# Eight-core attention and expert kernel: five homes for the residual rows, another order of the weight gathers

## Chip, cores and metric

The kernel runs on the 8 cores of one Trainium2 chip. One program serves all cores; each core owns half of the rows of one of four batch items. The metric is the device time in microseconds of the slowest core, as the median over runs. Rows of the trace below are of core 3 unless they say another; it is the slowest core of the profiled execution.

## The reference, cut to what matters

Per batch item (T = 4096 rows, D = 1024), with H = 16 heads, q and k features of 16, v features of 64:

```python
q, k, v = x @ Wq.T, x @ Wk.T, x @ Wv.T          # per head 16, 16, 64
qf, kf  = feature_map(q), feature_map(k)        # layernorm over 16, then the outer product: 256 features
o       = causal_linear_attention(qf, kf, v)    # state 256 x 64 per head, divided by the running sum z
x1      = layernorm(x + o @ Wo.T)
sel     = argmax(gelu(x1[:, -1] @ Wp1 + bp1) @ Wp2 + bp2)     # one of 8 experts per batch item
h       = gelu(x1 @ W1[sel] + b1[sel])          # 1024 -> 2048
r       = h @ W2[sel] + b2[sel]                 # 2048 -> 1024
out     = layernorm(x1 + 0.3 * (r @ Wo2 + bo))
```

The residual rows x that are added to `o @ Wo.T` are the subject here: in the program they are the input `xres`, 2048 rows per core, read in chunks of 128 rows (512 KB in float32).

## The kernel before, in words

A core works in three stages. **Projections**: 32 chunks of 128 rows (16 of the other half, 16 of its own) are projected, and the attention state is summed up. For each of the 16 own chunks (NO = 16) the running state is stored in `pre[j]`, 1300 bfloat16 per partition, side by side in the buffer PRE (`pre[i] = PRE[:, 1300 i : 1300 (i+1)]`). **Attention** over the 16 own chunks, about 212 to 403 us. **Expert**: four blocks of 512 rows go through W1, W2 and Wo2 of the chosen expert, from about 402 us to the end, TensorE nearly without a gap.

*The attention loop.* Every engine runs its own written-out order over i = 0..15. TensorE in iteration i does `output(i, 0)`, the transposes `kq(i+2)`, `output(i, 1)`, two scores of chunk i+1, half of the output projection `wo(i-1, 0)` (line 527), `oT(i)`, `qfT(i+1)`, two more scores, and `wo(i-1, 1)`. VectorE in iteration i begins with `residual(i-2)` (line 1087): it waits until `wo(i-2)` has been computed and until chunk i-2 of `xres` has landed, and adds the product from PSUM to the residual rows in place. Only then come the two `divide`s of chunk i, the feature products, and `var1(i-2)` (bn_stats, lines 1093 and 1094). `output(i, 1)` on TensorE writes the PSUM pair that `residual(i-2)` reads, so it waits for that addition (line 498 is the first matmul behind the wait). ScalarE's `norm1(i-3)` (line 802) in iteration i reads the residual buffer and writes x1 over `vx[i-3]`; semaphore `x1` counts these.

*The homes of the residual rows.* `xr` is three buffers of 4 KB per partition, chunk i in `xr[i % 3]`. SyncE's queue issues the loads in order (line 336). For i >= 3 it first waits for `x1 >= i - 2`, that is for norm1 of chunk i-3, which frees the buffer. Between the loads of chunks 7 and 8 stand `transposes(0)` (line 317): four DMA transposes of x1 chunks 0 to 3 into X1T, the right-hand side of the first expert block. The broadcast load of `bo` stands before load 6. The queue is strictly in order: what waits holds up all behind it.

*The gathers.* GpSimd in iteration i does the masks of chunk i+1 and `even_odd(i+3)`, and after some iterations issues weight loads on its own DMA queue: biases and the first half of W1 after iteration 4, the second half after 6 (line 249, 4 MB each in float32, converted to bfloat16 on the way), the four quarters of W2 (line 256, 2 MB each) after 9, 10, 11 and 13, both halves of Wo2 (lines 287 and 288, 2 MB each) after 14. W2 lands in PRE, over stored states that TensorE has used up: quarter f covers PRE columns 4096 f to 4096 (f+1), and `load_w2(f)` waits for the `output` of the last chunk whose state lies there. Wo2 lands over `xn`, and waits for the `kq` transposes that read it.

*The change-over.* After the loop TensorE runs `hidden(0, 0)`, `hidden(0, 1)` (line 646; they need both halves of W1 and `transposes(0)`), then `wo(15)`, then the rest of block 0: 14 more `hidden`, then line 671, which needs all four quarters of W2. ScalarE computes four gelus (line 870), then std1 and norm1 of chunks 14 and 15, then the further gelus. There are four PSUM banks between `hidden` and gelu.

```python
                if i >= 3:
                    eng.wait_ge(s["x1"], i - 2)
                if i == 8:
                    eng.wait_ge(s["t_ps"], T_AT["rt", 1] + 1)
                    transposes(0)
                eng.dma_start(xr[i % 3], d["xres"][128 * i:128 * (i + 1), :]).then_inc(s["xr%d" % (i % 3)], 16)
```

Of the kernel before, what the change touches and what calls it, by code (L numbers as in the profile page):

```python
# [6 lines left out]
F32 = mybir.dt.float32  # L7
BF16 = mybir.dt.bfloat16
I32 = mybir.dt.int32
AF = mybir.ActivationFunctionType  # L10
# [10 lines left out]
NO = 16  # L21
# [10 lines left out]
C_SC, C_ME, C_MO, C_OMM, C_EPS, C_EPS4 = 0, 1, 2, 4, 5, 6  # L32
C_M8, C_GB, C_XL, C_WP2, C_BP1, C_BP2, C_M, C_B1, C_B2 = 8, 268, 300, 308, 316, 317, 325, 326, 342
C_E8, C_ONE, C_N = 350, 358, 486


T_ORDER = [("kq", 0), ("qfT", 0), ("qfT", 1), ("rt", 0)]
# [7 lines left out]
T_AT = {u: n for n, u in enumerate(T_ORDER)}  # L45
# [13 lines left out]
def p_o(i, half):  # L59
    return half if i == 0 else 3 * i + 1 + half  # L60
# [15 lines left out]
def g_r(st, dt):  # L76
# [3 lines left out]
SEMS = ("iota setup cst wo wo2_0 wo2_1 qf_last one wkc wqc qk_ps v_ps st_ps sq var std cr v kf pre pre8 stot "  # L80
        "sfree qf8 eo eoz xlb t_ps t s_ps s p_ps p qf mask var1 std1 rstd1 x1 wp rt1 rt2 rt3 rt4 rt5 idx bias "
        "w2 g_ps g bo xb var2 std2 rstd2 y st0 st1 m0 wk0 wk1 wq0 wq1 wq2 wq3 wv0 wv1 wv2 wv3 "
        "x0 x1b x2 x3 x4 x5 xr0 xr1 xr2 w1 xt ph yh").split()


def build_nc():
    nc = bass.Bass("TRN2", target_bir_lowering=False)
    d = {}
# [10 lines left out]
    with ExitStack() as stack:  # L99
# [19 lines left out]
        st = en(nc.sbuf_tensor("st", [128, 128], F32))  # L119
# [45 lines left out]
        att = [ATT[:, 2048 * i:2048 * (i + 1)] for i in range(2)]  # L165
        BO = WP[:, 16384:18432].bitcast(F32)
        xr = [XR[:, 1024 * i:1024 * (i + 1)] for i in range(3)]
        kT = [KQ[:, 896 * i:896 * i + 256] for i in range(2)]
        qeo = [KQ[:, 896 * i + 256:896 * i + 768] for i in range(2)]
        qf8T = [KQ[:, 896 * i + 768:896 * i + 896] for i in range(2)]  # L170
# [23 lines left out]
        @blk.gpsimd  # L194
        def _(eng):
            eng.iota(iod, pattern=[[1, 128]], base=0, channel_multiplier=-1)
            eng.iota(io[:, 0:16], pattern=[[-32, 4], [-8, 4]], base=0, channel_multiplier=1)
            eng.iota(io[:, 16:18], pattern=[[1, 2]], base=0, channel_multiplier=2)
            eng.iota(io[:, 24:28], pattern=[[1, 4]], base=0, channel_multiplier=4)
            eng.iota(io[:, 40:48], pattern=[[1, 8]], base=8, channel_multiplier=0).then_inc(s["iota"], 1)  # L200

            def load_x(ci):
                if ci >= NX:
                    eng.wait_ge(s["v_ps"], 2 * (ci - NX) + 2)
                src = d["xo"][ci] if ci < NO else d["xw"][ci - NO]
                eng.dma_start(xt[ci % NX], src).then_inc(xsem[ci % NX], 16)

            def own_rows(j):

                eng.wait_ge(s["pre"], j + 1)  # L210
                if j == 0:
                    eng.wait_ge(s["setup"], 1)
                eng.tensor_tensor(pre[j][:, 1040:1300], pre[j][:, 1040:1300], mask8, ALU.mult).then_inc(s["pre8"], 1)

            eng.memset(XN[:, 10752:11776], 0.0).then_inc(s["eoz"], 1)
            load_x(0)
            for j in range(4):
                eng.dma_start(WP[:, 4096 + 2048 * j:4096 + 2048 * (j + 1)],
                              d["wv"][:, 2048 * j:2048 * (j + 1)]).then_inc(s["wv%d" % j], 16)
                if j == 1:  # L220
                    load_x(1)
            for ci in range(2, 2 * NO):
                load_x(ci)
                if ci == NO:
                    eng.dma_start(WO[:], d["wo"]).then_inc(s["wo"], 16)
                if ci >= NO + NX + 1:
                    own_rows(ci - NO - NX - 1)
            def even_odd(i):

                x4 = xe[i % 2].rearrange("p (b a g f) -> p b a g f", a=2, g=8, f=16)  # L230
                q4 = xn[i][:, 0:256].rearrange("p (b g f) -> p b g f", g=8, f=16)
                if i >= 2:
                    eng.wait_ge(s["t_ps"], T_AT["kq", i - 2] + 1)
                else:
                    eng.wait_ge(s["kf"], NO + i + 1)
                for a in range(2):
                    ins = eng.tensor_copy(x4[:, :, a, a::2, :], q4[:, :, a::2, :])
                ins.then_inc(s["eo"], 1)

            def masks(i, u0):  # L240
                for u in (u0, u0 + 1):
                    eng.wait_ge(s["s"], 4 * i + u + 1)
                    a4 = att[i % 2][:, 512 * u:512 * (u + 1)]
                    eng.affine_select(a4, a4, pattern=[[0, 4], [1, 128]], compare_op=ALU.is_ge, fill=0.0,  # L244
                                      base=0, channel_multiplier=-1).then_inc(s["mask"], 1)

            def load_w1(k):

                eng.indirect_dma_start(W1E[:, 8192 * k:8192 * (k + 1)], None, d["W1"],
                                       bass.IndirectOffsetOnAxis(ap=idx[:, k:k + 1], axis=0)).then_inc(s["w1"], 16)  # L250

            def load_w2(f):


                eng.wait_ge(s["p_ps"], p_o((4096 * (f + 1) - 1) // 1300, 1) + 1)
                eng.indirect_dma_start(W2E[:, 4096 * f:4096 * (f + 1)], None, d["W2"],
                                       bass.IndirectOffsetOnAxis(ap=idx[:, 8 + f:9 + f], axis=0)).then_inc(s["w2"], 16)

            for j in range(NO - NX - 1, NO - 2):
                own_rows(j)  # L260
            eng.wait_ge(s["eoz"], 1)
            even_odd(0)
            even_odd(1)
            own_rows(NO - 2)
            own_rows(NO - 1)
            masks(0, 0)
            masks(0, 2)
            even_odd(2)
            for i in range(NO):
                if i + 1 < NO:  # L270
                    masks(i + 1, 0)
                    masks(i + 1, 2)
                if i + 3 < NO:
                    even_odd(i + 3)
                if i == 4:
                    eng.wait_ge(s["idx"], 1)
                    eng.indirect_dma_start(CF[:, C_B1:C_B1 + 16], None, d["b1"],
                                           bass.IndirectOffsetOnAxis(ap=idx[:, 24:25], axis=0)).then_inc(s["bias"], 16)
                    eng.indirect_dma_start(CF[:, C_B2:C_B2 + 8], None, d["b2"],
                                           bass.IndirectOffsetOnAxis(ap=idx[:, 24:25], axis=0)).then_inc(s["bias"], 16)  # L280
                if i in (4, 6):
                    load_w1((i - 4) // 2)
                if i in (9, 10, 11, 13):
                    load_w2((9, 10, 11, 13).index(i))
                if i == 14:
                    eng.wait_ge(s["t_ps"], T_AT["kq", 10] + 1)
                    eng.dma_start(WO2[:, 0:4096], d["wo2"][:, 0:4096]).then_inc(s["wo2_0"], 16)
                    eng.dma_start(WO2[:, 4096:8192], d["wo2"][:, 4096:8192]).then_inc(s["wo2_1"], 16)
            eng.wait_ge(s["bo"], 1)

            eng.wait_ge(s["t_ps"], T_AT["qfT", 2 * NO - 1] + 1)
            eng.wait_ge(s["p_ps"], p_o(NO - 1, 1) + 1)

            eng.wait_ge(s["x1"], NO)
            for i in range(NO):
                if i >= 4 and i % 4 == 0:
                    eng.wait_ge(s["var2"], i)
                eng.tensor_tensor(xb[i % 4], vx[i][:, 0:1024], BO, ALU.add).then_inc(s["xb"], 1)  # L298

        @blk.sync  # L300
        def _(eng):
# [20 lines left out]
            for i in range(NO):  # L322
                if i == 2:

                    eng.wait_ge(s["t_ps"], T_AT["rt", 0] + 1)
                if i == 6:

                    eng.wait_ge(s["t_ps"], T_AT["rt", 5] + 1)
                    eng.dma_start(BO, d["bo"].broadcast_to([128, D])).then_inc(s["m0"], 16)
                if i >= 3:  # L330
                    eng.wait_ge(s["x1"], i - 2)
                if i == 8:

                    eng.wait_ge(s["t_ps"], T_AT["rt", 1] + 1)
                    transposes(0)
                eng.dma_start(xr[i % 3], d["xres"][128 * i:128 * (i + 1), :]).then_inc(s["xr%d" % (i % 3)], 16)

            def store(i):
                eng.wait_ge(s["y"], i + 1)
# [350 lines left out]
        def _(eng):  # L690
# [107 lines left out]
            def norm1(i):  # L798

                o = 8 * (i % 2)  # L800
                eng.wait_ge(s["rstd1"], i + 1)
                eng.activation(vx[i][:, 0:1024], xr[i % 3], AF.Identity, bias=st[:, o + 4:o + 5],
                               scale=st[:, o + 3:o + 4]).then_inc(s["x1"], 1)

            def router(n):
# [90 lines left out]
        def _(eng):  # L896
# [184 lines left out]
            def residual(i):  # L1081

                n = p_wo(i)
                y = xr[i % 3]
                eng.wait_ge(s["p_ps"], n + 1)
                eng.wait_ge(s["xr%d" % (i % 3)], 16 * (i // 3 + 1))
                eng.tensor_tensor(y, y, pp[n % 2][:], ALU.add).then_inc(s["p"], 1)  # L1087

            def var1(i):

                o = 8 * (i % 2)
                y = xr[i % 3]
                eng.bn_stats(st[:, 16:22], y[:, 0:512])
                eng.bn_stats(st[:, 22:28], y[:, 512:1024])
                eng.drain()
# [207 lines left out]
```

## Time and profile before

| | us |
|---|---|
| median of 3 runs | 689.03 |
| lowest, highest | 688.8, 689.77 |
| the profiled execution, its own time | 692.75 |
| its span (core 3, the slowest) | 691.2 |
| its fastest core (core 0), span | 668.9 |
| TensorE busy | 618.4 (89%) |
| VectorE busy | 335.6 (49%) |
| ScalarE busy | 305.6 (44%) |
| GpSimd busy | 139.4 (20%) |

The profiled execution takes 692.75 us, 1.55 us more than the span from the first to the last instruction of its slowest core. The spans of the eight cores lie 22 us apart. A profile's "idle before, releaser" names the last thing that an engine waited for; idle time of an engine that is not the bottleneck costs nothing by itself.

### The profile page before, as it was taken

What the parts mean: (1) busy time and instruction counts of PE and PEld (TensorE: products, weight loads), DVE (VectorE), ACT (ScalarE), POOL (GpSimd) and SP (SyncE); (2) the same over time, 40 slices, a digit from 0 to 9 for tenths busy, and PEclk for the clock granted to TensorE, in tenths of its full rate; (3) what the DMA queues carried; (4) which work ended last, traced back from release to release, by engine and by line L of the source; (5) the groups of instructions that cost most, each with busy time, mean ns of one, the idle gap of its engine ahead of it and who ended that gap; (6) DMA issues with size and microseconds to landing.
All of it is one profiled execution on the core that took longest, in us unless ns stands there. A gap on an engine that the chain in (4) does not pass through costs nothing.

```text
span 691.2 us, 12517 instructions; the slowest of 8 cores (668.9 to 691.2 us)
## 1 busy us (share of the span) xinstructions
PE 618.4 (89%) x4283; PEld 317.3 (46%) x4283; DVE 335.6 (49%) x774; ACT 305.6 (44%) x474; POOL 139.4 (20%) x185
## 2 busy tenths in 40 slices
PE   1899999999997987766787699999999999999995
PEld 0456555445555654433454344444444444444442
DVE  5477877989996467755776440006000600060006
ACT  0333336455566366654575546215322532253224
POOL 4001101212124234432443304002200220022000
PEclk9999999999996699997899899999999999999998
DMA  9943593312002000881954740302030203020003
GB/s 160 180 74 47 77 154 45 49 24 40 14 28 97 2 2 31 156 197 47 183 110 106 160 115 1 62 0 93 1 61 1 122 1 62 1 122 1 1 0 153
DMA packets 29550, 48.05 MB, mean 70 GB/s; under 512 B 18464, under 2 KB 18480, under 8 KB 28336
## 3 DMA queue, kind: packets, MB, share of 16 engines
q0 software_dynamic: 6544, 23.08, 20.7%
q1 hardware_dynamic: 22944, 24.15, 12.2%
q8 instruction: 37, 0.61, 0.3%
q14 instruction: 25, 0.20, 0.1%
HBM read 57.71 MB, written 8.39 MB: 96 GB/s over the span
## 4 chain that ended last, share of the span: by engine, by line
PE 72%; DMA 8%; DVE 7%; ACT 4%; DVEq 3%; issue 3%; SPq 1%; POOL 1%; another core or an unknown queue 0%; ACTq 0%; POOLq 0%
PE p L671 16%; PE p L646 16%; PE p L403 13%; PE p L683 7%; DMA xr<-xres 6%; PE p L371 6%; PE p L527 5%; DMA wproj<-xo 2%; PE p L418 2%; DVE xr L1087 2%; ACT qfT L774 1%; SPq L317 1%; PE p L479 1%; PE p L421 1%; DVEq L961 1%
## 5 line engine op out<-in xcount | busy, mean ns | idle before, releaser
L1203 DVE SCALAR_TENSOR_TENSOR xr<-p,feat 128x1024 f32<-128x1024 f32 x8 | 9.8, 1225 | 216.7 <-PE p L683 216.7
L646 PE MATMUL p<-x1T,wproj 128*128 128x512 bf16 x512 | 111.5, 379 | 0.6 <-ACT wo_h L870 0.6
L671 PE MATMUL p<-wo_h,pre 128*128 128x512 bf16 x512 | 111.2, 379 | 0.0
L403 PE MATMUL p<-wproj 128*128 128x512 bf16 x480 | 109.6, 382 | 0.0
L646 PEld LDWEIGHTS p<-x1T,wproj 128*128 128x128 bf16 x512 | 50.1, 98 | 61.2 <-issue 1.1
L671 PEld LDWEIGHTS p<-wo_h,pre 128*128 128x128 bf16 x512 | 50.1, 98 | 60.4
L244 POOL TENSOR_SCALAR_AFFINE_SELECT att<-att 128x512 bf16<-128x512 bf16 x64 | 54.6, 876 | 111.3 <-ACT att L784 111.3
L403 PEld LDWEIGHTS p<-wproj 128*128 128x128 bf16 x480 | 47.1, 99 | 54.8 <-issue 2.1
L712 ACT CAST vx<-p 128x512 bf16<-128x512 f32 x64 | 37.3, 588 | 62.4 <-PE p L403 62.4
L870 ACT ACTIVATE wo_h<-p,cf 128x512 bf16<-128x512 f32 x64 | 42.8, 687 | 47.6 <-PE p L646 47.6
L879 ACT ACTIVATE xn<-p,cf 128x512 bf16<-128x512 f32 x32 | 22.0, 688 | 88.5 <-PE p L671 88.5
L994 DVE TENSOR_TENSOR feat<-xn 128x2048 bf16<-128x2048 bf16 x47 | 60.4, 1285 | 0.5 <-issue 0.5
L298 POOL TENSOR_TENSOR feat<-vx,wproj 128x1024 f32<-128x1024 bf16 x8 | 16.9, 2136 | 200.8 <-DVE st L1221 174.0
L683 PE MATMUL p<-xn 128*128 128x512 bf16 x256 | 55.9, 379 | 0.0
L371 PE MATMUL p<-wproj 128*128 128x256 bf16 (+1 forms) x256 | 48.6, 334 | 2.6 <-DVE att L962 2.6
L1087 DVE TENSOR_TENSOR xr<-xr,p 128x1024 f32<-128x1024 f32 x16 | 19.5, 1221 | 47.3 <-PE p L527 24.1
L683 PEld LDWEIGHTS p<-xn 128*128 128x128 bf16 x256 | 25.0, 98 | 30.2
L498 PE MATMUL p<-pre,qfT 128*128 128x65 bf16 x256 | 14.6, 203 | 26.9 <-DVE xr L1087 26.4
L527 PE MATMUL p<-wo_h,xn 128*128 128x512 bf16 x128 | 36.7, 440 | 0.0
L784 ACT ACTIVATE att<-p 128x512 bf16<-128x512 f32 x64 | 35.2, 611 | 2.5 <-PE p L479 2.5
L768 ACT COPY kq<-p 128x896 bf16<-128x896 bf16 x16 | 14.5, 907 | 45.7 <-PE p L509 38.4
L527 PE MATMUL p<-wo_h,oT 128*128 128x512 bf16 x128 | 34.0, 414 | 0.0
(187 smaller groups left out, 795.4 us busy)
## 6 DMA issues: line engine op xcount, KB each, us to landing
xr<-xres SPq DMA_DIRECT2D x16, 512.0 KB, 4.5
out<-qfT SPq DMA_DIRECT2D x15, 512.0 KB, 2.6
wproj<-xo POOLq DMA_DIRECT2D x16, 256.0 KB, 5.9
wproj<-xw POOLq DMA_DIRECT2D x16, 256.0 KB, 3.8
wproj<-wv POOLq DMA_DIRECT2D x4, 512.0 KB, 15.1
wo_h<-wo POOLq DMA_DIRECT2D x1, 2048.0 KB, 19.7
xn<-wo POOLq DMA_DIRECT2D x2, 1024.0 KB, 12.1
pre<-wk SPq DMA_DIRECT2D x2, 512.0 KB, 7.1
```

The costliest lines, as they stand in the source:

```text
L244: eng.affine_select(a4, a4, pattern=[[0, 4], [1, 128]], compare_op=ALU.is_ge, fill=0.0, base=0, channel_multiplier=-1).then_inc(s["mask"], 1)
L371: ins = eng.matmul(qkb[n % 2][:, c0:512], x[:, 128 * k:128 * (k + 1)], wqk3[:, k, c0:512], start=(k == 0), stop=(k == 7))
L403: ins = eng.matmul(vb[n % 3], x[:, 128 * k:128 * (k + 1)], wv3[:, k, 512 * w:512 * (w + 1)], start=(k == 0), stop=(k == 7))
L527: ins = eng.matmul(pp[n % 2][:, 512 * w:512 * (w + 1)], OT[i % 2][:, 128 * k:128 * (k + 1)], WO[:, 1024 * k + 512 * w:1024 * k + 512 * (w ...
L646: ins = eng.matmul(g, W1E[:, 2048 * k + 128 * ft:2048 * k + 128 * (ft + 1)], x1t3[:, k, :], start=(k == 0), stop=(k == 7))
L671: ins = eng.matmul(g, W2E[:, 1024 * f + 128 * dt:1024 * f + 128 * (dt + 1)], HSB[:, 512 * f:512 * (f + 1)], start=(f == 0), stop=(f == 15))
L683: ins = eng.matmul(pp[n % 2][:, 512 * w:512 * (w + 1)], RT[:, 512 * k + 128 * tc:512 * k + 128 * (tc + 1)], WO2[:, 1024 * k + 512 * w:1024 ...
L712: eng.copy(v3[:, 8 * w:8 * (w + 1), 0:64], vb[n % 3].rearrange("p (h c) -> p h c", c=64)).then_inc(s["v"], 1)
L784: eng.activation(att[i % 2][:, 512 * u:512 * (u + 1)], sb[n % 2], AF.Square, scale=0.25).then_inc(s["s"], 1)
L870: eng.activation(HSB[:, 512 * ft:512 * (ft + 1)], g, AF.Gelu, bias=CF[:, C_B1 + ft:C_B1 + ft + 1]).then_inc(s["g"], 1)
L994: return eng.tensor_tensor(dst.rearrange("p (h d i) -> p h d i", d=8, i=16), window(x, 0, [[24, 16], [0, 8], [1, 16]]), window(x, 0, [[24, ...
L1087: eng.tensor_tensor(y, y, pp[n % 2][:], ALU.add).then_inc(s["p"], 1)
```

## The change

The homes of the residual rows become five: the three buffers of before, and two in PRE, columns 0 to 2047 (home 3, over the states of chunks 0 and 1) and 2048 to 4095 (home 4, over those of chunks 1 to 3). Chunk i goes to home RES[i]. Chunks 3 and 4 are loaded as soon as `output(1, 1)` and `output(3, 1)` have been computed. Each later chunk waits for norm1 of the chunk that held its home last: that is five chunks back for chunks 5 to 12, and three back for chunks 13, 14 and 15. Every home has its own semaphore. All users of `xr[i % 3]` in the attention loop use `res[RES[i]]`; the expert stage keeps `xr[i % 3]`.

The quarter of W2 that lands on PRE 0 to 4095 can only be gathered when home 3 and home 4 are free for good (norm1 of chunk 9). It moves to the end: quarters 1, 2, 3 of W2 after GpSimd's iterations 8, 10, 12, quarter 0 after 13; the halves of Wo2 after 11 and 14. `transposes(0)` moves from before load 8 to after load 12.

```diff
+RES = [0, 1, 2, 3, 4, 0, 1, 2, 3, 4, 0, 1, 2, 0, 1, 2]
+RES_USE = [RES[:_i].count(RES[_i]) for _i in range(NO)]
+RES_PREV = [max([_j for _j in range(_i) if RES[_j] == RES[_i]], default=-1) for _i in range(NO)]
...
+        res = xr + [PRE[:, 2048 * i:2048 * (i + 1)].bitcast(F32) for i in range(2)]
...
-                if i in (9, 10, 11, 13):
-                    load_w2((9, 10, 11, 13).index(i))
-                if i == 14:
-                    eng.wait_ge(s["t_ps"], T_AT["kq", 10] + 1)
-                    eng.dma_start(WO2[:, 0:4096], d["wo2"][:, 0:4096]).then_inc(s["wo2_0"], 16)
-                    eng.dma_start(WO2[:, 4096:8192], d["wo2"][:, 4096:8192]).then_inc(s["wo2_1"], 16)
+                if i in (8, 10, 12):
+                    load_w2(i // 2 - 3)
+                if i == 13:
+                    eng.wait_ge(s["x1"], max(_j for _j in range(NO) if RES[_j] >= 3) + 1)
+                    load_w2(0)
+                if i in (11, 14):
+                    eng.wait_ge(s["t_ps"], T_AT["kq", 7 if i == 11 else NO - 1] + 1)
+                    k = (i - 11) // 3
+                    eng.dma_start(WO2[:, 4096 * k:4096 * (k + 1)],
+                                  d["wo2"][:, 4096 * k:4096 * (k + 1)]).then_inc(s["wo2_%d" % k], 16)
...
-                if i >= 3:
-                    eng.wait_ge(s["x1"], i - 2)
-                if i == 8:
-                    eng.wait_ge(s["t_ps"], T_AT["rt", 1] + 1)
+                if i in (3, 4):
+                    eng.wait_ge(s["p_ps"], p_o(1 if i == 3 else 3, 1) + 1)
+                elif RES_PREV[i] >= 0:
+                    eng.wait_ge(s["x1"], RES_PREV[i] + 1)
+                eng.dma_start(res[RES[i]], d["xres"][128 * i:128 * (i + 1), :]).then_inc(s["xr%d" % RES[i]], 16)
+                if i == 12:
                     transposes(0)
-                eng.dma_start(xr[i % 3], d["xres"][128 * i:128 * (i + 1), :]).then_inc(s["xr%d" % (i % 3)], 16)
...
-                y = xr[i % 3]
+                y = res[RES[i]]
                 eng.wait_ge(s["p_ps"], n + 1)
-                eng.wait_ge(s["xr%d" % (i % 3)], 16 * (i // 3 + 1))
+                eng.wait_ge(s["xr%d" % RES[i]], 16 * (RES_USE[i] + 1))
```

The last hunk is `residual`; `norm1` and `var1` change in the same way.

## Rows read from the trace of the kernel before

**Rows 1.** Span and granted clock of each core: cores 1 and 3.
```profile
core 1: 686.7 us, clock 0.952
...
core 3: 691.2 us, clock 0.952
```

**Rows 2.** The chain that ended last, 200 to 460 us of core 3, by line.
```profile
by line: DMA xr<-xres 16.9%; PE p L527 13.5%; PE p L671 9.9%; PE p L646 9.4%; issue 5.2%; DVE xr L1087 4.3%; ACT qfT L774 3.4%; SPq L317 2.5%; PE p L479 2.5%; ACT vx L802 2.2%; PE p L509 2.0%; PE p L498 2.0%; PE p L517 1.9%; PE p L469 1.9%;
```

**Rows 3.** Who waited for whom, core 3: total us, times, longest.
```profile
PE p L498 <- DVE xr L1087: 26.4, 14, 8.2
...
DVE xr L1087 <- DMA xr<-xres: 22.6, 5, 7.9
```

**Rows 4.** VectorE's residual additions on core 3 (chunks 4 to 8, 12, 13): start us, us.
```profile
286.32 1.21 DVE L1087 TENSOR_TENSOR xr<-xr,p 128x1024 f32<-128x1024 f32 x1
...
297.22 1.22 DVE L1087 TENSOR_TENSOR xr<-xr,p 128x1024 f32<-128x1024 f32 x1 [1.86 <-DMA xr<-xres]
...
314.15 1.22 DVE L1087 TENSOR_TENSOR xr<-xr,p 128x1024 f32<-128x1024 f32 x1 [7.89 <-DMA xr<-xres]
...
325.67 1.22 DVE L1087 TENSOR_TENSOR xr<-xr,p 128x1024 f32<-128x1024 f32 x1 [2.80 <-PE p L527]
...
337.60 1.22 DVE L1087 TENSOR_TENSOR xr<-xr,p 128x1024 f32<-128x1024 f32 x1 [2.89 <-DMA xr<-xres]
...
381.44 1.22 DVE L1087 TENSOR_TENSOR xr<-xr,p 128x1024 f32<-128x1024 f32 x1 [2.44 <-PE p L527]
...
394.30 1.22 DVE L1087 TENSOR_TENSOR xr<-xr,p 128x1024 f32<-128x1024 f32 x1 [6.97 <-DMA xr<-xres]
```

**Rows 5.** The same line on core 5: chunks 10, 11 and 12.
```profile
352.37 1.22 DVE L1087 TENSOR_TENSOR xr<-xr,p 128x1024 f32<-128x1024 f32 x1
...
361.72 1.22 DVE L1087 TENSOR_TENSOR xr<-xr,p 128x1024 f32<-128x1024 f32 x1 [0.30 <-issue]
...
370.72 1.22 DVE L1087 TENSOR_TENSOR xr<-xr,p 128x1024 f32<-128x1024 f32 x1 [1.50 <-PE p L527]
```

**Rows 6.** The same line on core 1: chunks 4 and 13.
```profile
287.00 1.22 DVE L1087 TENSOR_TENSOR xr<-xr,p 128x1024 f32<-128x1024 f32 x1 [1.16 <-PE p L527]
...
389.42 1.22 DVE L1087 TENSOR_TENSOR xr<-xr,p 128x1024 f32<-128x1024 f32 x1 [6.77 <-DMA xr<-xres]
```

**Rows 7.** SyncE's queue on core 3: loads 5, 6, 13 and the first transposes.
```profile
287.13 0.33 SPq L336 DMA_DIRECT2D xr<-xres  x1
...
296.56 0.33 SPq L336 DMA_DIRECT2D xr<-xres  x1
...
327.00 6.54 SPq L317 DMA_TRANSPOSE x1T<-vx  x4
...
382.69 0.33 SPq L336 DMA_DIRECT2D xr<-xres  x1
```

**Rows 8.** Issue to landing, us: load 6, issued at 296.56, and load 12, issued at 369.2.
```profile
DMA to landing us min/median/max: 17.5/17.5/17.5
...
DMA to landing us min/median/max: 4.8/4.8/4.8
```

**Rows 9.** GpSimd's issues on core 3: second half of W1 and last quarter of W2.
```profile
295.94 0.97 POOL L249 DMA_INDIRECT wproj<-W,idx  x1 [0.15 <-issue]
...
381.59 0.97 POOL L256 DMA_INDIRECT pre<-W,idx  x1 [0.15 <-issue]
```

**Rows 10.** The four gathers of W2 (line 256): issue to landing, us.
```profile
DMA to landing us min/median/max: 10.5/12.2/12.6
```

**Rows 11.** Stretches of core 3: length, busy us (instructions) of five engines, PEclk, DMA share, GB/s.
```profile
278.00:312.00 34.00, 22.64 (x250) 13.82 (x248) 21.37 (x47) 21.10 (x30) 13.93 (x20) 0.99 0.90 179
312.00:318.00 6.00, 2.38 (x24) 1.32 (x25) 2.83 (x7) 0.81 (x2) 0.00 (x0) 0.50 0.32 108
324.00:414.00 90.00, 72.55 (x661) 41.12 (x660) 54.47 (x116) 52.15 (x74) 28.82 (x42) 0.91 0.63 130
```

**Rows 12.** TensorE on core 3 where the second expert matrix is first used.
```profile
434.16 3.19 PE L671 MATMUL p<-wo_h,pre 128*128 128x512 bf16 x14
```

More of the change, by code:

```diff
@@ L82 @@
         "w2 g_ps g bo xb var2 std2 rstd2 y st0 st1 m0 wk0 wk1 wq0 wq1 wq2 wq3 wv0 wv1 wv2 wv3 "
-        "x0 x1b x2 x3 x4 x5 xr0 xr1 xr2 w1 xt ph yh").split()
+        "x0 x1b x2 x3 x4 x5 xr0 xr1 xr2 xr3 xr4 w1 xt ph yh").split()
 def build_nc():
@@ L801, in norm1 @@
                 eng.wait_ge(s["rstd1"], i + 1)
-                eng.activation(vx[i][:, 0:1024], xr[i % 3], AF.Identity, bias=st[:, o + 4:o + 5],
+                eng.activation(vx[i][:, 0:1024], res[RES[i]], AF.Identity, bias=st[:, o + 4:o + 5],
                                scale=st[:, o + 3:o + 4]).then_inc(s["x1"], 1)
@@ L1091, in var1 @@
                 o = 8 * (i % 2)
-                y = xr[i % 3]
+                y = res[RES[i]]
                 eng.bn_stats(st[:, 16:22], y[:, 0:512])
```

## The prediction

> **What bounds the kernel now.** I read the cores first: the slowest two are core 3 at 691.2 us and core 1 at 686.7 [rows 1]; the change must help both. Then the chain that ended last, between 200 and 460 us, where all that changes lies. Its largest part, 16.9%, is neither an engine nor a weight load but the transfer of the residual rows [rows 2]. The waits say how it gets there: VectorE sat idle for 22.6 us in five waits for `xres`, and TensorE for 26.4 us behind VectorE's residual addition, since `output(i, 1)` needs the PSUM pair that this addition reads [rows 3]. So a late load stops VectorE, then TensorE.
>
> How much that costs is read from the starts of the residual additions, called r4, r5 and so on after their chunk. Undisturbed, core 5 goes from r11 to r12 in 370.72 - 361.72 = 9.00 us, while VectorE still has 1.50 us of idle time waiting for the output projection: that period is TensorE's. From r10 to r11 it took 9.35 [rows 5]. On core 3 the nine periods from r4 to r13 take 394.30 - 286.32 = 107.98 us [rows 4] where 9 x 9.00 = 81.0 would do: 26.98 us too much. The pieces: r4 to r5 1.90 over 9.00, r5 to r6 7.93 over, r6 to r7 2.52 over, r7 to r8 2.93 over, r8 to r12 7.84 over in four periods, r12 to r13 3.86 over [rows 4]. r6 to r7 has no transfer in it; there TensorE runs at a granted clock of 0.50, its lower level of 1.2 GHz, straight after it had stood idle for load 6 in the stretch from 312 us [rows 11]. A wait thus costs twice: itself, and a slow stretch behind it.
>
> Why the loads are late: a load is issued when norm1 of three chunks ago ends. Load 5 goes out at 287.13, 0.81 us after r4 began [rows 4, 7], and is wanted at r5, 8.2 us later. Load 12, in a quiet stretch, landed in 4.8 us, in time; load 6, issued 0.6 us after the second half of W1, took 17.5 [rows 7 to 9]. Load 13, issued at 382.69 behind the last quarter of W2, let its addition start at 394.30, 11.6 us later [rows 4, 7, 9]. Load 8 stood behind 6.54 us of issuing transposes [rows 7].
>
> **The change, part by part.** *Loads 3 and 4* go out after `output(1, 1)` and `output(3, 1)`, more than two chunks before their additions. They weren't waited for on core 3 up to r4 (no transfer stands at r4 [rows 4]): 0 us. SyncE is held only by waits that end before the next load's own condition.
>
> *Loads 5 to 12* now wait for the chunk five back, so each goes out two periods earlier: about 0.8 us after the addition three chunks before its own, 3 x 9.00 - 0.8 = 26.2 us ahead. The longest landing seen is 17.5 [rows 8], so 8.7 us are left, and I take every wait up to r12 as gone. What follows those waits goes too: the period at half clock after load 6 and its like between r8 and r12. From the 26.98 us I keep 3.86 for r13 (below) and 0.7 for two periods of 9.35 instead of 9.00 [rows 5]. On core 3: 26.98 - 3.86 - 0.7 = 22.4 us less. If the half-clock periods stayed, some 7 us of it would be lost; I count them as gone because on core 5 the clean periods follow each other with no fall [rows 5].
>
> *Loads 13, 14 and 15* don't gain: homes 3 and 4 go to W2, so they wait for norm1 three chunks back, as before. Load 13 goes out 382.69 - 381.44 = 1.25 us after r12 [rows 4, 7] and is wanted 7.75 us later. Before, the last quarter of W2 was issued at that moment; now quarter 0 is, and quarter 3 one chunk earlier. The 16 DMA engines were busy for 0.63 x 90 = 57 us between 324 and 414 us [rows 11], for all of W2 and Wo2, the transposes and eight loads. After r9 all of this but one quarter of W2 (10.5 to 12.6 us [rows 10]) and four loads still has to move, an estimate of 30 to 40 us of engine time issued within 36 us. So load 13 meets a busy transfer for certain. Between 4.8 us (quiet) and 17.5 (under W1) I take its own row, 11.6, being the same load beside the same kind of gather: 3.86 us stay. Load 14 is not on TensorE's path (`wo(15)` writes the other PSUM pair). Load 15 goes out after norm1(12), as before; were it late, norm1(15) on ScalarE would wait, and the four PSUM banks between `hidden` and gelu cover a few microseconds of that: 0 us.
>
> The Trainium skill ("DMA: Bandwidth & Descriptors", section "Anatomy of one DMA") has a fit of 2.0 us plus the bytes at 436 GB/s. A 2 MB quarter of W2 would take 6.8 us by it, and load 13 would land in time: 3.9 us less than the sum. The rows have 10.5 to 12.6 us for the quarter, and so the sum goes by them.
>
> *The gathers' order.* GpSimd's new waits are met when it gets there: quarter 1 after iteration 8 needs `output(6, 1)`, quarter 0 after 13 needs norm1 of chunk 9, and x1 is three chunks behind at most. The issue costs 0.97 us of GpSimd each [rows 9], as before, between masks that are early. Quarter 0 goes out near r12 as the last quarter did and is first read by line 671, which on core 3 begins at 434.16, 52.6 us after that issue [rows 9, 12]. Should load 13 come in time, some 5 us of it go; 47 us of cover stand against landings of at most 12.6 [rows 10]: 0 us.
>
> *`transposes(0)`* moves past loads 8 to 12 on SyncE's queue: those five lose the 6.54 us of issue ahead of them (in the sum through load 8). The four transposes now go out about a microsecond after r9 and are needed at `hidden(0, 0)` after r13, 40 us later. Load 13 is the next in the queue, three periods behind: 0 us.
>
> *Reading the homes in PRE* costs VectorE and ScalarE the same element counts: 0 us.
>
> **Sum.** Core 3: 691.2 - 22.4 = 668.8. Core 1: from r4 to r13 it took 389.42 - 287.00 = 102.42 us [rows 6], 21.42 over 81.0; less 3.86 and 0.7 that is 16.9 us gained: 686.7 - 16.9 = 669.8, the new slowest core. The span falls by 691.2 - 669.8 = 21.4 us; against the profiled execution's own time, 692.75 - 21.4 = 671.35. The median before lies 3.7 us under the profiled time; taking the fall from the median gives 689.03 - 21.4 = 667.6. I forecast 667.6.
>
> **Rivals.** *The last load comes in time too.* If the gathers are spread so that load 13 lands within 7.75 us, the 3.9 us go as well: 663.7. For it: load 12's 4.8 us. Against it: a gather is in flight then. It goes with the skill's fit above.
>
> *The end gets worse.* With the transfers piled up, loads 13 and 15 could take load 6's 17.5 us. Then r13 comes 1.25 + 17.5 - 9.0 = 9.8 us late instead of 3.9: 673.5; if load 15 too holds norm1(15) up, a few more, up to 680. The Trainium skill (same page, section "Queues, rings and completion order") says that each DMA engine goes round-robin between queues, packet by packet. By that, a backlog inside GpSimd's queue doesn't lengthen a load on SyncE's; it speaks against this rival, and the forecast would stand.
>
> *The period is longer than 9.00.* If half-clock stretches have causes other than the loads, or chunks run at 9.7 beside a gather, 0.7 to 0.8 us in each of nine periods stay: 674.
>
> *Slower: quarter 0 of W2 comes too late.* It now is the last one gathered and all of line 671 waits for all four. Place: the first matmul of line 671, once. It costs what the landing exceeds 47 us by; to end above 689 it would have to land 68 us after its issue, five times the longest of rows 10. The rows speak against it.
>
> *It doesn't do what it says*: three of sixteen loads keep the old distance, and that is in the forecast.
>
> **Chances.** Forecast 0.65; last load in time 0.14; worse end 0.11; longer period 0.07; slower 0.03. About 0.2% (1.4 us) is what a measurement of this kernel can tell from no change; all cases but the last are faster by far more. A little of the longer period's case is given to no change: faster 0.95, same 0.02, slower 0.03. The forecast's own range, with r13's wait between half and one and a half times its size and one or two slow stretches either way, is 664 to 672. To 8 in 10, with the two nearest rivals: 660 to 676.
>
> **What would show it.** In the profile after: VectorE's line for the residual addition waits for `xres` once or twice, near r13, for some 5 to 8 us in all, not five times for 22.6; TensorE's wait at line 498 falls from 26.4 to under 10; the periods from r4 to r12 are 9.0 to 9.4 us with the granted clock at 1.0 through them; the landings of loads 5 to 12 may stay long, without a waiter; line 646 waits for no transposes and line 671 for no gather. The cores end nearer to each other. Wrong would be: periods of 10 to 11 us without a transfer wait, half-clock stretches between r5 and r12, a wait of GpSimd before a gather, or TensorE idle ahead of line 671.

## The result, and the profile after

The changed kernel takes 708.97 us (median of 10 runs, 700.53 to 715.52) against 689.09 us before (10 runs). The ratio is 1.0229, with a 95% interval of 1.0179 to 1.0279: slower, clear of noise, where 667.6 us was forecast; whether by a full 2% the interval leaves open. The ratios, here and in the table of the experiments, leave out runs in the chip's slower state, for which a run with late cores can be taken (five of the changed kernel's ten, three of e10's five), and the quotients of the medians are 1.029 here and 1.027 for e10. The profiled execution took 707.78 us. The spans of its cores fall into two groups:

```profile
core: us from the first to the last instruction, mean granted TensorE clock
core 0: 702.7 us, clock 0.944
core 1: 662.1 us, clock 0.973
core 2: 706.2 us, clock 0.941
core 3: 664.4 us, clock 0.972
core 4: 656.5 us, clock 0.976
core 5: 704.8 us, clock 0.944
core 6: 665.2 us, clock 0.971
core 7: 692.1 us, clock 0.955
```

Cores 1, 3, 4 and 6 end at 656 to 665 us. The forecast had 668.8 for core 3 and 669.8 for core 1; part of the rest is that r4, where its sum begins, came at 277.1 to 282.6 us on these four and not at 286 to 287 as in [rows 4, 6]. Cores 0, 2, 5 and 7 end at 692 to 706. The metric takes the worst of eight. Which cores are the late ones changes from run to run.

Core 2, the slowest. The residual additions (line 1100, VectorE's timeline: start us, us; chunks 4, 5, 7, 12 and 13), to be laid beside [rows 4]:

```profile
283.46 1.21 DVE L1100 TENSOR_TENSOR pre<-pre,p 128x1024 f32<-128x1024 f32 x1
...
292.46 1.22 DVE L1100 TENSOR_TENSOR xr<-xr,p 128x1024 f32<-128x1024 f32 x1
...
310.45 1.22 DVE L1100 TENSOR_TENSOR xr<-xr,p 128x1024 f32<-128x1024 f32 x1
...
356.59 1.22 DVE L1100 TENSOR_TENSOR xr<-xr,p 128x1024 f32<-128x1024 f32 x1 [1.50 <-PE p L540]
...
409.88 1.22 DVE L1100 TENSOR_TENSOR xr<-xr,p 128x1024 f32<-128x1024 f32 x1 [43.06 <-DMA xr<-xres]
```

From r4 to r12 it takes 356.59 - 283.46 = 73.13 us, eight periods of 9.14 with no wait for a transfer; 8 x 9.00 + 0.7 = 72.7 was forecast. Then r13 waits 43.06 us for load 13. The waits of core 2 (total us, times, longest), to be laid beside [rows 3] (line 511 was line 498 before):

```profile
DVE xr L1100 <- DMA xr<-xres: 43.1, 1, 43.1
...
PE p L511 <- DVE xr L1100: 42.0, 8, 39.3
```

One wait in place of five, and nearly twice as long as the five together. The chain that ended last says what load 13 waited for (start us, us, what):

```profile
330.07 3.09 SPq L329
...
333.22 5.83 SPq L329
...
339.09 27.93 SPq L329
...
367.06 18.19 SPq L329
...
385.35 24.44 DMA xr<-xres
```

SyncE needed 55.18 us to issue the four transposes (3.09, 5.83, 27.93 and 18.19 us), where it had needed 6.54 us before [rows 7]. Load 13, whose trigger came 1.25 us after r12 and so would have gone out at 357.8, stood behind them in the queue until 385.35, and then took 24.4 us to land; the transposes' packets were still moving (526 of them between 385 and 390 us). Even on a good core the four took far longer than before. Core 4, SyncE's timeline:

```profile
323.72 17.97 SPq L329 DMA_TRANSPOSE x1T<-vx  x4
```

That core's r13 is hardly affected, since its four were issued 10 us ahead of load 13.

What they met is on GpSimd's timeline of core 2: quarter 2 of W2 goes out 1.0 us ahead of the transposes, half of Wo2 8.4 us after them, then quarters 3 and 0.

```profile
329.10 0.96 POOL L262 DMA_INDIRECT pre<-W,idx  x1 [0.16 <-issue]
...
338.50 0.59 POOL L299 DMA_DIRECT2D xn<-wo  x1
...
347.70 1.00 POOL L262 DMA_INDIRECT pre<-W,idx  x1 [0.15 <-issue]
...
356.74 0.94 POOL L262 DMA_INDIRECT pre<-W,idx  x1 [0.15 <-issue]
```

The stretches of core 2 (length, busy us of PE, PEld, DVE, ACT, POOL with instructions, granted clock, DMA share, GB/s):

```profile
330.00:340.00 10.00, 8.35 (x100) 5.41 (x101) 8.79 (x21) 7.03 (x10) 4.64 (x8) 1.00 0.80 152
...
340.00:350.00 10.00, 8.39 (x101) 5.31 (x101) 8.40 (x18) 7.03 (x10) 5.03 (x7) 1.00 1.62 72
...
380.00:390.00 10.00, 0.00 (x0) 0.00 (x0) 0.00 (x0) 0.00 (x0) 0.00 (x0) 0.50 1.44 51
```

In the last two the DMA engines are counted as fully busy and more, yet move 51 to 72 GB/s. In the kernel before, where the transposes had the queues to themselves, core 3 had in the stretch that holds all four:

```profile
327.00:334.00 7.00, 6.22 (x65) 3.79 (x66) 5.98 (x14) 5.04 (x9) 2.89 (x3) 1.00 1.12 117
```

And the packets recorded, counted by their start in 5 us (a transpose's are of 256 bytes, 1024 for each; a gather's of 8192):

```
from    256 B: count, mean ns     8192 B: count, mean ns
changed, core 2 (55.18 us of issue):
340     1540     52                20    3491
345      136    283                14    4903
355      175    176                60     639
375      147    584                32     624
changed, core 3 (17.76 us of issue):
340       50     31               100     716
345     1998     25                40     901
before, core 3:
327     1804     55                 1     787
332     2292     18                 0
337        0                       81     691
```

Alone, the transposes move their 4096 packets in about 8 us, and a gather 80 to 110 packets in 5 us. On the good core 3 the two take long turns, each at its own pace. On core 2 both crawl at first, and a single gather packet takes up to 16.0 us (at most 1.7 on core 3); from 355 us the gathers' packets take their usual 0.63 us again, while the transposes still get only 120 to 319 through in 5 us.

### The profile page after: what moved, and what is told of

Read it like the earlier page. It is cut to its first block, busy times and chain, and to the rows that moved or that the text cites. A ratio compares the mean times of both kernels' runs of the same rounds, so it can differ in the third digit from the quotient of the medians.

```text
span 706.2 us, 12452 instructions; the slowest of 8 cores (656.5 to 706.2 us)
## 1 busy us (share of the span) xinstructions
PE 606.3 (86%) x4217; PEld 315.4 (45%) x4283; DVE 338.1 (48%) x774; ACT 305.4 (43%) x474; POOL 139.3 (20%) x185
## 3 DMA queue, kind: packets, MB, share of 16 engines
q1 hardware_dynamic: 22944, 24.15, 17.6%
## 4 chain that ended last, share of the span: by engine, by line
PE 68%; DVE 8%; SPq 8%; DMA 5%; DVEq 4%; issue 3%; ACT 3%; POOL 0%; another core or an unknown queue 0%; ACTq 0%; POOLq 0%
PE p L684 16%; PE p L659 15%; PE p L416 13%; SPq L329 8%; PE p L696 7%; PE p L384 5%; DMA xr<-xres 3%; PE p L540 3%; PE p L431 2%; DMA wproj<-xo 2%; DVE xr L1100 1%; DVEq L1108 1%; PE p L434 1%; DVEq L974 1%; PE p L511 1%
## 5 line engine op out<-in xcount | busy, mean ns | idle before, releaser
L416 PE MATMUL p<-wproj 128*128 128x512 bf16 x461 | 106.9, 379 | 1.0
L1100 DVE TENSOR_TENSOR xr<-xr,p 128x1024 f32<-128x1024 f32 x12 | 14.7, 1222 | 58.8 <-DMA xr<-xres 43.1
L511 PEld LDWEIGHTS p<-pre,qfT 128*128 128x128 bf16 x256 | 12.3, 104 | 55.0 <-issue 51.8
L787 ACT COPY qfT<-p 128x1024 bf16<-128x1024 bf16 x32 | 33.0, 1033 | 1.9 <-PE p L482 1.9
L540 PE MATMUL p<-wo_h,xn 128*128 128x512 bf16 x119 | 31.6, 412 | 1.7 <-issue 1.5
```

Source lines behind the costliest of these rows:

```text
L416: ins = eng.matmul(vb[n % 3], x[:, 128 * k:128 * (k + 1)], wv3[:, k, 512 * w:512 * (w + 1)], start=(k == 0), stop=(k == 7))
L540: ins = eng.matmul(pp[n % 2][:, 512 * w:512 * (w + 1)], OT[i % 2][:, 128 * k:128 * (k + 1)], WO[:, 1024 * k + 512 * w:1024 * k + 512 * (w ...
```

## The experiments

Theory A: transposes and gathers in flight together hold each other up, the transposes hold SyncE's queue, and load 13 is behind them. Theory B: the new order's backlog of gathers alone makes load 13 late. Theory C: transposes issued late are slow wherever they stand. The table gives the time it takes SyncE to issue the four, least and most of the eight cores of the profiled execution. A core that takes over 35 us for them is called stuck.

| kernel | ratio to before (95% interval) | median us | four transposes, us |
|---|---|---|---|
| before | | 689.09 | 6.2 to 7.7 |
| changed | 1.0229 (1.0179 to 1.0279) | 708.97 | 15.2 to 55.2 |
| e1_quarter2_later | 0.9735 (0.9693 to 0.9776) | 672.43 | 6.1 to 7.6 |
| e2_tp_after13 | 0.9963 (0.9931 to 0.9995) | 690.05 | 16.8 to 29.7 |
| e3_old_tp_after12 | 0.9956 (0.9923 to 0.999) | 687.72 | 5.9 to 8.2 |
| e4_old_tp_after10 | 1.001 (0.9971 to 1.0049) | 694.10 | 17.6 to 19.2 |
| e5_tp_after10_quarter1_at9 | 0.9722 (0.9683 to 0.9761) | 671.27 | 6.6 to 8.6 |
| e6_tail_cleared | 0.9801 (0.9761 to 0.984) | 676.52 | 6.6 to 8.6 |
| e7_wo2_half_at10 | 0.9792 (0.9707 to 0.9877) | 675.81 | 17.3 to 19.6 |
| e8_old_new_gather_order | 1.0098 (1.0055 to 1.0141) | 695.78 | 10.8 to 12.5 |
| e9_wo2_after_load15 | 0.963 (0.9598 to 0.9663) | 666.19 | 6.4 to 8.9 |
| e10_none_at12 | 1.0136 (1.0067 to 1.0206) | 710.27 | 17.9 to 61.3 |
| e11_tp_one_by_one | 0.9718 (0.9645 to 0.9791) | 671.59 | one at a time |
| e12_changed_again | a single run | 715.17 | 17.6 to 63.3 |

**e1: one gather moved by one chunk.** In the changed kernel:

```diff
-                if i in (8, 10, 12):
-                    load_w2(i // 2 - 3)
+                if i in (8, 11, 12):
+                    load_w2((8, 11, 12).index(i) + 1)
```

> The changed kernel, with one thing moved: quarter 2 of W2 is gathered after GpSimd's iteration 11 instead of 10, so that the four transposes, issued about 1 us after r9, meet no gather until r10. Theory A (256-byte transpose packets and 8 KB gather packets get in each other's way; the transposes hold SyncE's queue and load 13 stands behind them): the part of the transposes that is issued before the next gather goes at the pace of before (6.5 us for four), all cores issue them within 20 us, load 13 is waited for by at most 5 us, slowest core 665 to 680. Theory B (the backlog of gathers by itself makes load 13 late): the backlog at r12 is as large as before, so load 13 stays 30 to 45 us late on several cores and the time stays at 700 to 710.

672.43 us. The four are issued in 6.1 to 7.6 us on all eight cores. Core 7, the slowest (SyncE, then chunks 12 and 13 on VectorE):

```profile
332.39 7.13 SPq L329 DMA_TRANSPOSE x1T<-vx  x4
```

```profile
358.74 1.22 DVE L1100 TENSOR_TENSOR xr<-xr,p 128x1024 f32<-128x1024 f32 x1 [1.50 <-PE p L540]
...
373.50 1.22 DVE L1100 TENSOR_TENSOR xr<-xr,p 128x1024 f32<-128x1024 f32 x1 [8.87 <-DMA xr<-xres]
```

The whole loss against before, and 36.5 us between the medians of the two versions, hung on a gather that went out 1 us ahead of the transposes. The backlog at load 13 is the same as before the move, and its wait is 6.8 to 8.9 us instead of up to 44.8: theory B falls. The wait is a little over the 5 us that were expected.

**e2: load 13 ahead of the transposes.** `if i == 12:` becomes `if i == 13:`.

> The changed kernel with the four transposes after load 13 instead of after load 12, gathers unchanged. Theory A: load 13 goes out 1.25 us after r12 and is waited for by 2 to 6 us at most on every core; the transposes now meet quarter 0 of W2 and Wo2 and take 20 to 50 us, so that the wait moves to hidden(0, 0) (line 659 for DMA x1T) and to load 14 or 15; time 690 to 715. Theory B: load 13 is still waited for by 30 to 45 us on several cores.

690.05 us. On core 5, SyncE's timeline and the waits between 340 and 450 us (line 659 is `hidden(0, 0)` and what follows, line 646 before):

```profile
360.68 29.66 SPq L329 DMA_TRANSPOSE x1T<-vx  x4
...
390.44 0.98 SPq L347 DMA_DIRECT2D xr<-xres  x2
```

```profile
DVE xr L1100 <- DMA xr<-xres: 20.1, 2, 13.8
...
PE p L659 <- DMA x1T<-vx: 13.4, 1, 13.4
```

Load 13 is waited for by at most 6.31 us there. The 13.8 us are load 14's, now the one behind the transposes, and line 659 waits 13.4 us for the transposed rows themselves. The loss has moved to whatever stands behind, or needs, the transposes, as A says.

**e3 and e4: the kernel before, with only the transposes moved**, behind load 12 and behind load 10:

```diff
-                if i == 8:
-                    eng.wait_ge(s["t_ps"], T_AT["rt", 1] + 1)
-                    transposes(0)
                 eng.dma_start(xr[i % 3], d["xres"][128 * i:128 * (i + 1), :]).then_inc(s["xr%d" % (i % 3)], 16)
+                if i == 12:          # e4: i == 10
+                    transposes(0)
```

> The kernel before, with one part of the change alone: the four transposes after load 12 instead of before load 8. There is no gather after GpSimd's iteration 12 in that kernel, so they go out in a quiet stretch. Theory A: issued in 6.5 to 8 us on every core, load 8 no longer waits for them (2.9 us less on a core like core 3), load 13 not later; time 680 to 690, no core over 695. Theory C (transposes issued late are slow wherever they stand, whatever is in flight): they take 15 to 55 us to issue, and load 13 is late by tens of us: over 700.

> The kernel before, with the four transposes after load 10, right behind the gather of quarter 1 of W2 (GpSimd's iteration 10) and ahead of that of quarter 2 (iteration 11). Theory A: they take 15 us or more to issue on most cores, load 11 stands behind them and is late, and a pair of cores differs; time 695 to 725. Theory C: the same. Theory B (only the backlog of gathers counts, which is here that of the kernel before): no change, 685 to 692.

e3: 687.72 us, issued in 5.9 to 8.2 us. Late is not slow: theory C falls. e4, where the same four stand between two gathers, 17.6 to 19.2 us on every core; core 7, SyncE's timeline:

```profile
348.26 19.11 SPq L317 DMA_TRANSPOSE x1T<-vx  x4
```

Load 11 goes out behind them at 367.47 and r11 comes 15.3 us after r10 instead of about 9. But the time was expected at 695 to 725, and the ratio, 1.001 (0.9971 to 1.0049), can't be told from before; the medians, 694.10 against 690.06 on the same chip, leave room for a few us. The 18 us are mostly covered, and load 8 lost its own delay (r7 to r8 takes 9.0 us on all cores, 11.5 to 12.9 before). In this kernel two transfers beside the transposes cost a steady 18 us of issue, and no core shows tens of us; e10 below shows that two can do that too.

**e5: transposes in the other quiet gap.** In the changed kernel `transposes(0)` follows load 10, and quarter 1 of W2 goes out after iteration 9 instead of 8.

> The changed kernel with the transposes after load 10 (0.8 us after r7) and quarter 1 of W2 gathered after GpSimd's iteration 9 instead of 8, so that W1 has landed and nothing is gathered until about 9 us later. Theory A (transposes and gathers get in each other's way, and load 13 stands behind): issued in 6 to 8 us on every core, no wait for load 13 beyond 9 us, time 668 to 676, like e1. If only the gather issued right ahead of them mattered, and not the position, both versions are equal within 1%. Theory B (backlog alone): the backlog at r12 is larger than in e1 by the later quarter 1, so slower than e1 by tens of us.

671.27 us, issue 6.6 to 8.6 us, as e1. It is the gap that counts, not its place.

**e6 and e9: the end.** Both on top of e5. In e6 quarter 0 of W2 and both halves of Wo2 go out after iteration 14; e9 adds one wait ahead of Wo2:

```diff
+                if i == 14:
+                    eng.wait_ge(s["x1"], max(_j for _j in range(NO) if RES[_j] >= 3) + 1)
+                    load_w2(0)
+                    eng.wait_ge(s["t_ps"], T_AT["kq", NO - 1] + 1)
+                    eng.wait_ge(s["xr%d" % RES[NO - 1]], 16 * (RES_USE[NO - 1] + 1))    # e9 only
+                    for k in range(2):
+                        eng.dma_start(WO2[:, 4096 * k:4096 * (k + 1)], ...
```

> As e5, and the end cleared for load 13: quarter 0 of W2 and both halves of Wo2 go out after GpSimd's iteration 14, so that at load 13 only quarter 3 of W2, issued 9 us earlier, can be in flight. If the wait for load 13 (7 to 9 us of VectorE's idle time in e1, of which 1.5 is there anyway) is contention with the gathers at that moment, it falls to under 3 us and the time by 3 to 5 us against e1 and e5: 665 to 670. The late gathers have 38 us of cover before line 684, so no wait there. If load 13 is late because of its place in the queue or its trigger, the time stays at 671 to 674.

676.52 us: worse than e5. Core 5 of e6, chunks 12 to 15, and TensorE's wait between 300 and 470 us:

```profile
360.43 1.22 DVE L1098 TENSOR_TENSOR xr<-xr,p 128x1024 f32<-128x1024 f32 x1 [1.50 <-PE p L538]
...
369.43 1.22 DVE L1098 TENSOR_TENSOR xr<-xr,p 128x1024 f32<-128x1024 f32 x1 [3.10 <-PE p L538]
...
385.67 1.22 DVE L1098 TENSOR_TENSOR xr<-xr,p 128x1024 f32<-128x1024 f32 x1 [8.34 <-DMA xr<-xres]
...
393.53 1.22 DVE L1098 TENSOR_TENSOR xr<-xr,p 128x1024 f32<-128x1024 f32 x1 [4.91 <-DMA xr<-xres]
```

```profile
PE p L657 <- ACT wo_h L881: 8.1, 1, 8.1
```

r13 now comes 9.00 us after r12, so its wait had been contention with the gathers. But loads 14 and 15 are issued into 6 MB of late transfers: r14 comes 16.2 us after r13 and r15 7.9 us after r14, ScalarE waits 6.3 us before std1 of chunk 15, the four PSUM banks between `hidden` and gelu run out, and TensorE stands 8.1 us.

> As e6, but both halves of Wo2 wait on GpSimd until load 15 has landed; quarter 0 of W2 still goes out after iteration 14. In e6 load 13 came in time and loads 14 and 15, issued into 6 MB of late transfers, came late instead and held TensorE up for 8 us behind ScalarE. If that is the whole of it, r13 comes 9.0 us after r12, TensorE's wait at line 657 or so goes to about 0.6 us, and the time is 666 to 670, the best so far; Wo2 has 50 us from then to its first use. If the late part has another cause, it stays at 675 to 677.

666.19 us, 3.7% (3.4 to 4.0) under before: the version that beats both. Core 1, the slowest in its profile, chunks 4 and 12 to 15, and its waits:

```profile
287.20 1.22 DVE L1099 TENSOR_TENSOR pre<-pre,p 128x1024 f32<-128x1024 f32 x1 [1.06 <-PE p L539]
...
360.16 1.22 DVE L1099 TENSOR_TENSOR xr<-xr,p 128x1024 f32<-128x1024 f32 x1 [1.50 <-PE p L539]
...
369.17 1.22 DVE L1099 TENSOR_TENSOR xr<-xr,p 128x1024 f32<-128x1024 f32 x1 [3.11 <-PE p L539]
...
381.20 1.22 DVE L1099 TENSOR_TENSOR xr<-xr,p 128x1024 f32<-128x1024 f32 x1 [4.12 <-DMA xr<-xres]
...
384.11 1.22 DVE L1099 TENSOR_TENSOR xr<-xr,p 128x1024 f32<-128x1024 f32 x1
```

```profile
POOL xn L298 <- DMA xr<-xres: 12.6, 1, 12.6
...
DVE xr L1099 <- DMA xr<-xres: 4.1, 1, 4.1
...
PE p L658 <- ACT wo_h L882: 0.6, 1, 0.6
```

r4 to r13 takes 81.97 us, against 107.98 in [rows 4]. GpSimd's 12.6 us of waiting for load 15 cost nothing: no wait of TensorE for Wo2 stands in any core's waits.

**e7: a plain load instead of the gather.** On top of e1 the first half of Wo2 goes out after iteration 10 instead of 11.

> As e1 (672.4), but the first half of Wo2, a plain converting load of 2 MB from GpSimd's queue, goes out after iteration 10, just ahead of the transposes; the quarters of W2 after 8, 11, 12, 13. Theory A with any large transfer on that queue: the transposes take 15 us or more to issue on most cores and load 13 is waited for by more than in e1, 675 to 710. If only the indirect gathers get in the way: issued in 6 to 9 us, time like e1.

675.81 us; the four take 17.3 to 19.6 us. So a plain load of that queue gets in the way as a gather does. Load 13 is waited for by 6.3 us at most in the profile, less than in e1, where more was expected. But in two of four runs single cores fell behind the rest by 9 us and more (core 4 at 678 us in one, cores 2 and 6 at 678 and 683 in the other), which gives 680 and 685 us.

**e8: the gathers' new order alone**, in the kernel before, with the transposes in their old place.

> The kernel before (three homes, transposes before load 8) with the new order of the gathers alone: quarters 1, 2, 3, 0 of W2 after iterations 8, 10, 12, 13, halves of Wo2 after 11 and 14. Theory A: quarter 1 now goes out just about when the transposes do, so they take about 18 us to issue instead of 6.5, load 8 behind them is late by some 10 us more, and the time is 695 to 710. If the order of the gathers is harmless by itself: 685 to 692.

695.78 us, ratio 1.0098. Quarter 1 goes out 0.7 us ahead of the transposes and they take 10.8 to 12.5 us, less than the 18 expected; no second transfer follows while they are issued. Load 8 stands behind them, and r7 to r8 takes 16.1 to 17.8 us where it took 11.5 to 12.9 before, most of the loss. The new order is slower than the old one by itself.

**e10: no third transfer.** I took the tens of us to come from a third gather reaching transposes that weren't through. In the changed kernel quarter 3 moves from after iteration 12 to after 13.

> The changed kernel with quarter 3 of W2 gathered after GpSimd's iteration 13 (ahead of quarter 0) instead of 12; the transposes still stand behind load 12, right behind quarter 2, with half of Wo2 a chunk later, as in e4, where two transfers followed each other and all cores issued them in 17 to 19 us. If the 45 to 55 us of four cores come from a third and fourth transfer following before the transposes are through, all cores now issue them within 30 us, load 13 is waited for by at most 15 us and no core is over 685. If they come from the changed kernel's position of the transposes or from the homes in PRE, some cores stay at 40 us and more and the time at 700 to 710.

That theory fell: cores 4 and 7 took 61.3 and 46.5 us, although nothing was issued on GpSimd's queue between 8.4 and 26.7 us behind the first transpose. On core 4 the packets crawl (69 small and 9 large ones from 343 to 348 us) before the next gather is issued at 355.23. Its four:

```profile
328.56 61.28 SPq L329 DMA_TRANSPOSE x1T<-vx  x4
```

**e11: one transpose at a time**, behind loads 9, 10, 11 and 12, gathers as in the change.

> The changed kernel, gathers unchanged, with one transpose each behind loads 9, 10, 11 and 12 instead of four behind load 12. Theory A in its plain form (every transpose that meets a gather is held by it): the first three meet quarter 1 or 2 of W2 only at their edges (each is a quarter of the packets), load 13 stands behind one transpose and not four, so it is waited for by at most 15 us on all cores and the time falls to 670 to 690. If any transpose beside a gather can stick for tens of us, whatever its size, some core still waits 30 us or more for a load and the time stays over 700.

671.59 us. The first, issued while the second half of W1 is still landing, takes 4.3 to 7.1 us, the others 1.2 to 3.0, also the second and the fourth, which go out about a microsecond behind quarters 1 and 2 of W2. Core 2, the fourth (GpSimd, then SyncE):

```profile
331.64 0.97 POOL L262 DMA_INDIRECT pre<-W,idx  x1 [0.15 <-issue]
...
332.61 1.50 SPq L350 DMA_TRANSPOSE x1T<-vx  x1
```

None stuck. That a single one is through before it can come to that is likely, and isn't shown.

**e12: the changed kernel once more.**

> The changed kernel once more, unaltered, to see on which cores the transposes stick. Theory P (two neighbouring cores, 2k and 2k + 1, get in each other's way): again at most one core of each pair takes over 35 us to issue the four, the other 15 to 27. Theory Q (each core by itself, at random): among the slow cores some pairs have both or, as often as not, neither.

715.17 us. In the changed kernel's profile and in e2 just one core of each neighbouring pair was the slower one. Here cores 4 and 5 both stuck (37.1 and 63.3 us) and cores 6 and 7 neither. Core 4:

```profile
329.82 37.13 SPq L329 DMA_TRANSPOSE x1T<-vx  x4
```

Theory P, as stated, falls.

## Why the prediction was wrong

*What bounded the kernel* was read rightly: the loads' lateness and the half-clock stretches behind it. On core 2 of the changed kernel r4 to r12 takes 73.13 us against 72.7 forecast; the granted clock there is 1.00 from 283 to 356 us; loads 5 to 12 have no waiter on any core. On the four good cores there is one wait, of 3.5 to 6.8 us at r13, where the signs had 5 to 8. Five homes do what they were priced at.

*The step that failed* is the one on `transposes(0)`: "Load 13 is the next in the queue, three periods behind: 0 us." It kept the 6.54 us of issue from a row in which no gather was in flight, although the same text had worked out that after r9 the DMA engines are full, and had noted that the transposes go out "about a microsecond after r9", where quarter 2 of W2 also goes out. The runs put in its place: 15 to 63 us for the four beside two gathers (changed kernel and e12), 6.1 to 7.6 us once the gather ahead is moved (e1). The three periods, some 27 us, cover the good cores and not the others, and the slowest of eight sets the time. In the rows of before the warning stood in load 6, 17.5 us behind a gather [rows 8]; I applied it to loads and not to transposes.

*The rule on queues* was weighed for load 13 only, as a comfort. The counts of core 2 from 355 us on show the small packets as the ones that starve: 175 of them in 5 us beside 60 of 8 KB, where 1800 to 2300 move alone. That is the direction of the rule of the Trainium skill ("DMA: Bandwidth & Descriptors", section "Queues, rings and completion order") that each DMA engine goes round-robin between queues, packet by packet. But the long turns of core 3, and the gather's fall from about 100 packets in 5 us to 14 on core 2, are more than taking turns.

*"Worse end" rival*: it named loads 13 and 15 and a backlog, and gave 673.5 to 680. The backlog was not the cause (e1), nor was the size near.

*The slower rival*, quarter 0 of W2 too late, didn't occur: in the changed kernel line 684 (671 before) waits for no transfer on any core.

*Load 13's own wait*, 3.86 us over the period: with the transposes out of the way it measured 2.6 us over 9.00 in e5 (slowest core: 372.31 - 360.69) and 5.8 in e1 (373.50 - 358.74). e9 shows it can be had for nothing. *The gathers' order at 0 us* failed too: alone it costs 1.0% in the old kernel (e8), mostly through the transposes. *The sum*, with the transposes moved into a gap, is near: 667.6 against 672.4 (e1) and 671.3 (e5). In e5 the slowest core takes 72.97 us from r4 to r12 and has a span of 669.9 us, where 669.8 was forecast; an r4 that is 0.7 us later than in [rows 6] and a wait at r13 that is 1.2 us shorter than the 3.86 cancel in part. What is too low is the 3.7 us taken off to get from the profiled execution to the median: e5's profiled execution takes 671.47 us, its median 671.27.

What stays open: why the four take 15 to 27 us on some cores and 37 to 63 on others beside the same transfers. A third gather isn't needed (e10), and a pair's neighbour isn't the whole of it (e12). In the traces one thing goes with it: on each of the 18 profiled cores that needed over 20 us for the four, some 8 KB packet took 5.1 to 17.1 us meanwhile, and on the other 86 that issued four in a row the longest took 2.7. What holds that packet isn't known. Nor is it excluded that the homes in PRE have a part: in e4, with three homes, no profiled core stuck and no core of ten runs ended above 698.8 us, while all the kernels in which cores stuck have five homes. In e7, with five homes and the plain load first, no profiled core stuck, but its spans suggest that single ones did in other runs. No run took the neighbour's transfers away.

## What to carry to other kernels

Before moving a DMA past others, list what else is in flight at its new time, on every queue, and price it from a row taken under that traffic; a duration from a quiet stretch is only the lower bound. A transfer of many small packets needs a gap in the large ones, or should be split so that each piece is short; and what stands behind it in an in-order queue inherits the whole delay. With eight cores the metric is the worst core, so a cost that falls on half of the cores at random counts in full.

## What the runs showed that I had not expected

Four DMA transposes (1 MB in packets of 256 bytes) take 6 to 9 us of issue in a gap and 10.8 to 12.5 beside one 2 MB transfer. Beside two they take 15 to 20 on most cores, 24 to 30 on some, and 37 to 63 where they stick; SyncE is held in the issue all that time, 27.93 us for one of them. While they stick, core 2 has three stretches of 10 us in which the DMA share reads 1.2 to 1.6 at 51 to 78 GB/s, where the quiet transposes read 1.12 at 117: a high share with little moved is the sign to look for, and behind it single 8 KB packets that take 5 to 17 us instead of under 3. Whether the first of the two is an indirect gather (e4) or a plain converting load (e7) makes no difference to the issue on the profiled cores: 17.6 to 19.2 against 17.3 to 19.6 us.
